# Half tiles of a mixture-of-experts kernel: 128 instead of 64 columns as weights in the second layer

## The chip, the cores and the metric

One core of a Trainium2 chip runs the whole kernel. The metric is the device time of one execution in microseconds (us).

## The reference

Four sequences of 1024 tokens with 256 features go through a gated cross attention (16 heads, 77 keys) and then through a gated mixture of experts; both are added to the residual. The change is in the second part, which is in essence:

```python
xf = layernorm(x).reshape(-1, 256)                 # 4096 tokens
probs = softmax(xf @ w_router)                     # 8 experts
topk_w, topk_idx = top_k(probs, 2)                 # each token goes to two experts
h = gelu(xf @ w1[e] + b1[e])                       # 256 -> 1024
y = h @ w2[e] + b2[e]                              # 1024 -> 256
out = x + tanh(g_ffn) * sum_over_chosen(topk_w * y)
```

## The kernel before

After the attention the rows (token, expert) lie sorted by expert in DRAM, and are worked off in 46 tiles: 25 full tiles of 256 rows (numbers 0 to 24), 14 small tiles of 128 rows (25 to 38) and 7 half tiles of 64 rows (39 to 45). A half tile holds at most 64 rows of one expert.

Each operand is split into a high and a low part in float16. `first_small` computes the first layer of a small or half tile: for one block c of 128 hidden units (there are 8) six matmuls, whose weights are 128 columns of w1 and whose moving side is the tile's rows (128, or 64 in a half tile). ScalarE applies the gelu (L1001) and VectorE splits the result into `small_h_hi` (L1308, in the profile the tile `prob`) and `small_h_lo` (L1310, `v_area`). For a half tile both write only the first 64 of the 128 columns of each block. `second_small` (L1793) then computes the second layer the other way round: the weights are the columns of the hidden rows, block c, and w2 moves through: 512 columns (high and low part side by side) for `small_h_hi`, 256 columns for `small_h_lo`, all 16 matmuls of a tile summed in one PSUM bank `Y`. VectorE adds bias, low part and share (L1322, L1326, L1329, on the first 64 partitions for a half tile), and GpSimd adds the rows to the output in DRAM with an indirect DMA (L856, `scatter_small`), which first waits until the one of the tile before has landed.

The order on each engine is written out by hand. In step j TensorE does, for c from 0 to 7, `first_small(j, c)` and then `second_small(j-1, c)`. In the steps 44 and 45 (`ahead`) two second-layer blocks follow each of the first four first-layer blocks, and the last four first-layer blocks stand alone; step 46 has only the second layer of tile 45. The second layer of half tiles stands in the steps 40 to 46. The expert's number is a register, so each matmul group also needs register instructions in TensorE's own queue (named PEldq in the rows), among the waits for semaphores (`ready`, L112).

Of the kernel before, what the change touches and what calls it, by code (L numbers as in the profile page):

```python
# [30 lines left out]
P = 128  # L31
# [74 lines left out]
def ready(eng, sem, item, per=1, part=None):  # L106


    value = item * per + (per if part is None else part)
    if isinstance(value, int) and value <= 0:  # L110
        return
    eng.wait_ge(sem, value)  # L112
# [374 lines left out]
def small_rows_of(tile):  # L487

    return HALF if tile >= MAX_TILES - HALF_TILES else P
# [18 lines left out]
def main_phase(nc, t, k, out, routed):  # L508
# [9 lines left out]
    Y = [NORM, PROJ]  # L518
# [3 lines left out]
    with ExitStack() as ctx:  # L522
# [170 lines left out]
        with nc.Block() as block:  # L693
# [890 lines left out]
            def _(pe):  # L1584
# [199 lines left out]
                        mm.then_inc(hid_ps, 1)  # L1784

                def second_small(t, e, c):
                    p, rows = t % 2, small_rows_of(t)
                    if c == 0:
                        ready(pe, y_bias, t - 2, SB)
                    if c % PER == 0:  # L1790
                        ready(pe, h_lo_sb, t, HID_BANKS, c // PER + 1)
                    for n, (h, width) in enumerate(((small_h_hi, 2 * D), (small_h_lo, D))):
                        mm = pe.matmul(Y[p][0:rows, 0:width], h[p][:, c * P:c * P + rows],  # L1793
                                       k.w2[:, bass.ds(e, 1), c].rearrange("p a i n -> p (a i n)")[:, 0:width],
                                       start=(c == 0 and n == 0), stop=(c == HC - 1 and n == 1), skip_group_check=True)
                    if c == HC - 1:
                        mm.then_inc(y_ps, 1)
# [3 lines left out]
                def step(m, par):  # L1801
                    j, mj, pj = item(m, par, 0)
                    if tile_exists(j):
                        e = expert(pe, j)
                        for q in range(HID_BANKS):
                            first_layer(j, mj, pj, e, q)
                            if q == 1:
                                small_experts(pe, experts, j, 0, 2)
                    elif isinstance(j, int):
                        for c in range(HC):  # L1810
                            if small_exists(j):
                                first_small(j, experts[j], c)
                            ahead = MAX_TILES - 2 <= j < MAX_TILES
                            if small_exists(j - 1) and not ahead:
                                second_small(j - 1, experts[j - 1], c)
                            if ahead and c < HC // 2:
                                second_small(j - 1, experts[j - 1], 2 * c)
                                second_small(j - 1, experts[j - 1], 2 * c + 1)
                    j, mj, pj = item(m, par, -1)
                    if tile_exists(j):  # L1820
                        e = expert(pe, j)
                        for b in range(SB):
                            second_layer(j, e, pj, b)
                            if b == 0 and isinstance(j, int):
                                small_experts(pe, experts, j + 1, 1, 2)
# [223 lines left out]
```

## Time and profile before

| | us |
|---|---|
| median of three runs | 651.38 (650.56 to 651.53) |
| the profiled execution | 654.88 |
| its span in the profile | 653.1 |
| TensorE matmul busy | 634.4 |
| VectorE busy | 453.9 |
| ScalarE busy | 331.1 |

The span is the time from the first to the last instruction in the trace; the profiled execution's own time is 1.8 us more. Matmuls overlap in their pipeline, so that the distance between the starts of two tells what one costs, and not its duration. The granted clock is given as a share of 2.4 GHz.

### The profile page before, as it was taken

How to read it: one execution, taken by the hardware profiler on the slowest of the kernel's cores; microseconds unless marked ns; L12 is line 12 of the kernel's file. 1: busy time of each engine (PE TensorE's matmuls, PEld its weight loads, DVE VectorE, ACT ScalarE, POOL GpSimd, SP SyncE). 2: the span in 40 equal slices, each digit the busy share in tenths (PEclk: the TensorE clock that was granted, in tenths of full speed). 3: DMA queues.
4: the chain of work that ended last, by engine and by line, in shares of the span. 5: the costliest groups of instructions: out<-in, count | busy, mean ns of one | idle time of the engine just before them, and what ended most of it. 6: DMA issues, size and time to landing. Idle time of an engine off the chain costs nothing.

```text
span 653.1 us, 20962 instructions
## 1 busy us (share of the span) xinstructions
PE 634.4 (97%) x6637; PEld 555.1 (85%) x6638; DVE 453.9 (70%) x1320; ACT 331.1 (51%) x741; POOL 309.7 (47%) x420
## 2 busy tenths in 40 slices
PE   7899999999999999999999999999999999999994
PEld 6699999999999989898888888888888888887552
DVE  5667888888888897789765646555564647777653
ACT  3757787877887786723242423333242324444331
POOL 6423367777777644776442323334242433333332
PEclk9979999999999999999999999999999999999998
DMA  6143354445555437423853333333333343433211
GB/s 207 39 130 116 127 171 158 156 155 160 160 170 166 132 131 213 101 77 75 200 76 60 50 49 49 51 51 59 56 47 59 43 55 55 52 56 42 35 19 13
DMA packets 86469, 62.43 MB, mean 96 GB/s; under 512 B 49249, under 2 KB 82087, under 8 KB 86247
## 3 DMA queue, kind: packets, MB, share of 16 engines
q1 hardware_dynamic: 73279, 43.47, 24.8%
q0 software_dynamic: 12992, 17.68, 15.7%
q8 instruction: 58, 0.95, 0.6%
q14 instruction: 36, 0.29, 0.2%
q10 hardware_dynamic: 104, 0.04, 0.0%
HBM read 28.07 MB, written 24.17 MB: 80 GB/s over the span
## 4 chain that ended last, share of the span: by engine, by line
PE 56%; DVE 1%; issue 1%; DMA 0%; POOLq 0%; ACT 0%; DVEq 0%; ACTq 0%
PE banks L1760 20%; PE banks L1743 19%; PE banks L1793 9%; PE banks L1779 7%; DMA out_dram<-prob_t,meta 0%; PE banks L1713 0%; POOLq L693 0%; DVE prob L1276 0%; DVE prob_t L1294 0%; DVE v_area L1278 0%; DVE prob L1308 0%; DVE v_area L1310 0%; PE banks L1680 0%; DVE prob_t L1298 0%; DVE prob_t L1326 0%
## 5 line engine op out<-in xcount | busy, mean ns | idle before, releaser
L991 ACT ACTIVATE stage<-banks,bias_t 128x256 f32<-128x256 f32 x200 | 83.9, 471 | 166.9 <-PE banks L1743 160.1
L1760 PE MATMUL banks<-w,prob 128*128 x800 | 132.4, 273 | 0.6 <-DVE v_area L1310 0.6
L1743 PE MATMUL banks<-x_t,w_hi 128*128 128x256 f16 x800 | 132.6, 273 | 0.1
L870 POOL DMA_INDIRECT out_dram<-prob_t,meta x46 | 75.6, 1644 | 100.2 <-DVE prob_t L1298 86.0
L1760 PE MATMUL banks<-w,v_area 128*128 x400 | 109.0, 273 | 0.0
L1743 PE MATMUL banks<-x_t,w_lo 128*128 128x256 f16 x400 | 109.0, 273 | 0.0
L1760 PEld LDWEIGHTS banks<-w,prob 128*128 128x128 f16 x800 | 78.2, 98 | 9.8 <-issue 0.8
L1743 PEld LDWEIGHTS banks<-x_t,w_hi 128*128 x800 | 78.1, 98 | 9.3 <-issue 0.2
L1001 ACT ACTIVATE stage<-banks,bias_t 128x128 f32<-128x128 f32 (+1 forms) x168 | 49.5, 346 | 71.0 <-PE banks L1779 70.8
L832 POOL DMA_INDIRECT routed<-row,pos x64 | 70.7, 1104 | 27.9 <-issue 14.6
L1672 PE MATMUL banks<-v_area,prob_t 128*128 128x34 f32 (+1 forms) x640 | 78.0, 279 | 0.3 <-DVE attn L1125 0.3
L1672 PEld LDWEIGHTS banks<-v_area,prob_t 128*128 128x128 f32 x640 | 74.7, 193 | 4.2 <-DVE attn L1125 0.5
L1779 PEld LDWEIGHTS banks<-x_t,w_hi 128*128 x672 | 50.8, 98 | 26.9 <-issue 12.4
L1278 DVE TENSOR_TENSOR v_area<-stage,prob 128x512 f16<-128x512 f32 x100 | 69.5, 695 | 3.4
L1294 DVE SCALAR_TENSOR_TENSOR prob_t<-banks,arena 128x256 f32<-128x256 f32 x50 | 21.0, 421 | 69.6 <-PE banks L1760 68.0
L856 POOL DMA_INDIRECT out_dram<-prob_t,meta x21 | 32.3, 1539 | 71.1 <-DVE prob_t L1329 61.8
L1779 PE MATMUL banks<-x_t,w_hi 128*128 128x128 f16 (+1 forms) x672 | 65.9, 211 | 0.0
L1793 PE MATMUL banks<-w,prob 128*128 (+1 forms) x168 | 63.9, 385 | 0.2
L1106 DVE TENSOR_REDUCE top<-prob 128x16 f32<-128x1232 f32 x32 | 45.8, 1431 | 22.2 <-ACT prob L910 22.2
L1779 PE MATMUL banks<-x_t,w_lo 128*128 128x128 f16 (+1 forms) x336 | 58.4, 210 | 0.0
L1276 DVE CAST prob<-stage 128x512 f16<-128x512 f32 x100 | 43.6, 436 | 15.6 <-ACT stage L991 13.8
L1653 PE MATMUL banks<-ident,prob 128*128 128x128 f32 x320 | 51.8, 277 | 0.1
(262 smaller groups left out, 1250.2 us busy)
## 6 DMA issues: line engine op xcount, KB each, us to landing
stage<-in_L_ffn_w_dram SPq DMA_DIRECT2D x32, 512.0 KB, 4.1
x_in<-in_x_dram SPq DMA_DIRECT2D x16, 256.0 KB, 4.0
x_res<-in_x_dram SPq DMA_DIRECT2D x16, 256.0 KB, 4.1
out_dram<-x_res SPq DMA_DIRECT2D x16, 256.0 KB, 2.7
routed<-turned SPq DMA_DIRECT2D x9, 265.0 KB, 3.8
out_dram<-prob_t,meta POOLq DMA_INDIRECT x67, 3.8
routed<-row,pos POOLq DMA_INDIRECT x64, 3.3
arena<-in_L_ffn_b_dram SPq DMA_DIRECT2D x1, 1024.0 KB, 5.8
```

The source lines that it names most:

```text
L832: pool.indirect_dma_start(routed[:, :], bass.IndirectOffsetOnAxis(ap=pos[:, held, tile, choice:choice + 1], axis=0), row[:, held, tile], N ...
L870: pool.indirect_dma_start(out[:, :], bass.IndirectOffsetOnAxis(ap=meta_of(j, pj)[:, b, E:E + 1].bitcast(U32), axis=0), y[:, pj, b], None, ...
L991: ins = act.activation(hid[:, c], H[:, q, c % PER * SLOTS:(c % PER + 1) * SLOTS], ACT.Gelu_apprx_tanh, bias=k.bias_t[:, bass.ds(e * HC + c ...
L1001: ins = act.activation(small_part(hid_flat, q)[:, c * P:c * P + n], H[:, q, c * P:c * P + n], ACT.Gelu_apprx_tanh, bias=k.bias_t[:, bass.d ...
L1106: dve.tensor_reduce(top_part(i, 0), prob[:, i % 2, 0:SCORES].rearrange("p (h k) -> p h k", k=KEYS), AX.X, ALU.max).then_inc(top_sb, 1)
L1278: dve.tensor_tensor(h_lo[:, pj, part], hid[:, part], h_hi[:, pj, part], ALU.subtract)\
L1653: pe.matmul(T[:, g, c * P:(c + 1) * P], prob[:, i % 2, (first + c) * P:(first + c + 1) * P], k.ident[:], is_transpose=True, start=(c == 0) ...
L1672: mm = pe.matmul(V[:, first * VW:(first + n) * VW], prob_t[:, c, :], k.v_rows[:, b, c, 0:n * VW], start=(c == 0), stop=(c == PCH - 1), ski ...
L1743: mm = pe.matmul(H[:, q, c % PER * SLOTS:(c % PER + 1) * SLOTS], w[:, bass.ds(e, 1), i, c * P:(c + 1) * P].rearrange("p a n -> p (a n)"), ...
L1760: mm = pe.matmul(Y[pj][:, b * D:(b + 1) * D], h[:, pj, c, b * P:(b + 1) * P], w[:, bass.ds(e, 1), c, :].rearrange("p a n -> p (a n)"), sta ...
L1779: mm = pe.matmul(H[:, q, c % PER * P:c % PER * P + rows], w[:, bass.ds(e, 1), i, c * P:(c + 1) * P].rearrange("p a n -> p (a n)"), x[:, i] ...
L1793: mm = pe.matmul(Y[p][0:rows, 0:width], h[p][:, c * P:c * P + rows], k.w2[:, bass.ds(e, 1), c].rearrange("p a i n -> p (a i n)")[:, 0:widt ...
```

## The change

The second layer of a half tile takes all 128 columns of block c of `small_h_hi` and `small_h_lo` as weights, where it took the first 64, and writes all 128 partitions of `Y[p]`, where it wrote the first 64. The upper 64 columns of a block are what an earlier tile left in the buffer; their results land in the upper 64 partitions of `Y[p]` and nobody reads them. Nothing else differs: for full small tiles `rows` was 128 already.

```diff
                 def second_small(t, e, c):
-                    p, rows = t % 2, small_rows_of(t)
+                    p = t % 2
                     if c == 0:
                         ready(pe, y_bias, t - 2, SB)
                     if c % PER == 0:
                         ready(pe, h_lo_sb, t, HID_BANKS, c // PER + 1)
                     for n, (h, width) in enumerate(((small_h_hi, 2 * D), (small_h_lo, D))):
-                        mm = pe.matmul(Y[p][0:rows, 0:width], h[p][:, c * P:c * P + rows],
+                        mm = pe.matmul(Y[p][:, 0:width], h[p][:, c * P:(c + 1) * P],
                                        k.w2[:, bass.ds(e, 1), c].rearrange("p a i n -> p (a i n)")[:, 0:width],
                                        start=(c == 0 and n == 0), stop=(c == HC - 1 and n == 1), skip_group_check=True)
```

## Rows read from the trace of the kernel before

**Rows 1.** The page: busy time of each engine, and the chain that ended last by engine.
```profile
PE 634.4 (97%) x6637; PEld 555.1 (85%) x6638; DVE 453.9 (70%) x1320; ACT 331.1 (51%) x741; POOL 309.7 (47%) x420
...
PE 56%; DVE 1%; issue 1%; DMA 0%; POOLq 0%; ACT 0%; DVEq 0%; ACTq 0%
```

**Rows 2.** Groups by form, TensorE's matmuls: busy us, mean ns | idle before.
```profile
L1793 PE MATMUL banks<-w,prob 128*64 x56 | 21.5, 397 | 0.2
```

**Rows 3.** Groups by form, TensorE's weight loads from 585 to 620 us.
```profile
L1793 PEld LDWEIGHTS banks<-w,v_area 128*128 128x128 f16 x35 | 3.4, 98 | 0.0
L1793 PEld LDWEIGHTS banks<-w,v_area 128*64 128x64 f16 x18 | 2.0, 109 | 0.0
```

**Rows 4.** Timeline of TensorE, step 39 (start us, duration us): second-layer blocks 1 and 2.
```profile
603.13 0.38 PE L1793 MATMUL banks<-w,prob 128*128 x1
...
603.63 0.38 PE L1793 MATMUL banks<-w,prob 128*128 x1
```

**Rows 5.** Timeline of TensorE, step 40: second-layer blocks 0 and 1.
```profile
607.36 0.40 PE L1793 MATMUL banks<-w,prob 128*64 x1
...
608.08 0.40 PE L1793 MATMUL banks<-w,prob 128*64 x1
```

**Rows 6.** Timeline of TensorE, late in step 39: second-layer blocks 5 and 6.
```profile
605.27 0.39 PE L1793 MATMUL banks<-w,prob 128*128 x1
...
605.87 0.39 PE L1793 MATMUL banks<-w,prob 128*128 x1
```

**Rows 7.** Waits that stand alone in TensorE's queue, in four windows: count, ns, first to last start.
```profile
L112 PEldq EVENT_SEMAPHORE  x7: 51/51/51, 601.3 to 617.2; - x7
...
L112 PEldq EVENT_SEMAPHORE  x5: 51/51/51, 617.2 to 628.8; - x5
...
L112 PEldq EVENT_SEMAPHORE  x3: 51/51/51, 628.8 to 635.2; - x3
...
L112 PEldq EVENT_SEMAPHORE  x3: 51/51/51, 635.2 to 640.7; - x3
```

**Rows 8.** Timeline of TensorE, steps 44 to 46.
```profile
630.50 0.40 PE L1793 MATMUL banks<-w,prob 128*64 x1
...
631.55 0.40 PE L1793 MATMUL banks<-w,prob 128*64 x1
...
635.98 0.40 PE L1793 MATMUL banks<-w,prob 128*64 x1
...
638.85 0.23 PE L1779 MATMUL banks<-x_t,w_hi 128*128 128x64 f16 x2
...
640.89 0.40 PE L1793 MATMUL banks<-w,prob 128*64 x1
...
643.59 0.27 PE L1793 MATMUL banks<-w,v_area 128*64 x1
```

**Rows 9.** Timelines of VectorE and GpSimd at the end, and one link of the chain.
```profile
641.37 0.40 DVE L1329 TENSOR_SCALAR prob_t<-prob_t,meta,gates 64x256 f32<-64x256 f32 x1
...
645.02 0.40 DVE L1329 TENSOR_SCALAR prob_t<-prob_t,meta,gates 64x256 f32<-64x256 f32 x1
...
637.08 1.49 POOL L856 DMA_INDIRECT out_dram<-prob_t,meta  x1 [2.24 <-DVE prob_t L1329]
...
642.52 1.49 POOL L856 DMA_INDIRECT out_dram<-prob_t,meta  x1 [3.75 <-DVE prob_t L1329]
...
646.45 1.43 POOL L856 DMA_INDIRECT out_dram<-prob_t,meta  x1 [2.44 <-DMA out_dram<-prob_t,meta]
...
642.52 3.15 DMA out_dram<-prob_t,meta
```

**Rows 10.** Windows: length, busy us (x instructions) by engine, granted clock, DMA share, GB/s.
```profile
607.36:613.14 5.78, 5.78 (x64) 2.93 (x65) 3.19 (x11) 2.08 (x8) 2.29 (x4) 1.00 0.34 41
...
604.95:607.36 2.41, 2.34 (x33) 1.69 (x30) 1.64 (x8) 1.04 (x4) 1.42 (x2) 1.00 0.11 20
...
34.00:36.00 2.00, 2.00 (x7) 1.71 (x7) 1.85 (x4) 0.28 (x1) 0.00 (x0) 0.50 0.55 192
```

## The prediction

> **What bounds the kernel now.** I read the page first: TensorE is busy for 634.4 of 653.1 us, no other engine for more than 453.9, and TensorE has by far the largest part of the chain that ended last [rows 1]. So what the change does on TensorE's path counts, and only there. The change touches one instruction shape: the second-layer matmuls with 64 columns of weights. The groups by form give 56 of those with 512 moving columns [rows 2]; there are as many with 256, so 112 matmuls and 112 weight loads, in seven tiles of eight blocks.
>
> What such a matmul costs is not its 397 ns, since matmuls overlap; I take the distance between starts from the timeline. The trace holds a fair pair. In step 39 the first layer is already that of a half tile (64 moving columns) while the second layer is still that of tile 38, with 128 columns of weights: from block to block TensorE takes 603.63 - 603.13 = 0.50 us [rows 4]. In step 40 only the width of the second layer's weights differs, and a block takes 608.08 - 607.36 = 0.72 us [rows 5]. Both blocks stream the same columns: 6 x 64 + 512 + 256 = 1152, which is 0.48 us at 2.4 GHz, the granted clock of the stretch (1.00) [rows 10]. The 0.22 us between them come once a block, where the queue of matmuls goes from 128-wide weights to 64-wide and back. The weight loads themselves hardly differ: 98 ns for 128 columns, 109 for 64 [rows 3]. I read it as loads that are not hidden behind the running matmul when the width of the array in use changes.
>
> But 0.50 us is not what TensorE can keep up. Later in step 39, with nothing but 128-wide weights, blocks come at 605.87 - 605.27 = 0.60 us [rows 6]: the matmuls wait for TensorE's own instruction queue, which has to decode 16 loads and matmuls and five register instructions per block. How fast that queue is by itself is seen at the waits at each step's beginning (two that stand alone per step): seven of them (the first row) from 601.3 to 617.2 us, which is three steps, so 15.9 / 3 = 5.3 us a step [rows 7]. In this stretch the array runs at three speeds (0.50, starved, 0.72) and the queue at one, so 5.3 us is the queue's own time. In the next two steps (the second row) it takes (628.8 - 617.2) / 2 = 5.8 us [rows 7], which is the array's time, 8 x 0.72 [rows 5]: by then the queue has run ahead and is full. So the bound of the steps 40 to 43 is the array now at 5.8, and would be the queue at 5.3.
>
> **The change part by part.**
>
> Steps 40 to 43. The array's need falls from 5.78 to 8 x 0.50 = 4.0 us a step, the queue's stays 5.3. The queue now begins step 44 at 628.8. If it is never held up, it gets there at 617.2 + 2 x 5.3 = 627.8: 1.0 us earlier. (The steps 40 and 41 it did at its own speed already. The array, which lagged behind it by about 1 us at the end, follows it closely afterwards; that lag comes back as part of the next term and isn't counted twice, since I follow the queue.)
>
> Step 44 (two second-layer blocks behind each of four first-layer ones). The array takes 631.55 - 630.50 = 1.05 us for such a group [rows 8] and would take 0.83. The queue takes 635.2 - 628.8 = 6.4 us for the step, and for step 45, which has the same instructions (the last two rows), 640.7 - 635.2 = 5.5 us [rows 7]. The difference is the time in which it was held by the full array in step 44: 0.9 us goes. Sum at the start of step 45: 1.0 + 0.9 = 1.9 us. The first second-layer matmul there moves from 635.98 to about 634.1.
>
> Step 45. From 635.98 to 640.89 [rows 8] the queue sets the length already; at both ends the matmuls come as soon as they are decoded. I take 0 for the step as a whole; at most 0.3 us, if the full queue holds it up in the middle. Inside it the array lags by up to 1 us and then catches up; this lag goes. The first-layer block 3 of tile 45 (now 638.85) moves by 1.9 + 3 x 0.22 = 2.5 us. This matters, for from there the chain goes over the gelu, VectorE's split and its finish of tile 44 to the scatter of tile 44 at 642.52 [rows 9]: 3.7 us that stay. So that scatter goes to 640.0.
>
> Step 46. The last second layer starts at 640.89 - 1.9 = 639.0. Now its last matmul starts 2.70 us later [rows 8]; eight blocks of 768 columns need 7 x 0.32 + 0.22 = 2.46, and the rest is a wait for VectorE's split, which moves by 2.5 and mostly vanishes: 0.2 us. So the last rows are ready at 645.42 - 2.1 = 643.3. In the pair before, the scatter came 642.52 - 641.77 = 0.75 us after VectorE's last operation [rows 9], so 644.05 for the last one. Its other condition is the landing of tile 44's: the two scatters stand 646.45 - 642.52 = 3.93 us apart, 3.15 of it the transfer [rows 9], so 643.9. The later of the two is 644.05, against 646.45 now: 2.4 us earlier. The scatter of tile 43 (637.08) must leave by 640.0 - 3.93 = 636.1 for this, 1.0 us earlier than now, and its inputs come at least 1.9 earlier. What follows the last scatter does not change.
>
> The cost that is added: 112 loads twice as wide. At 98 ns for the wide one [rows 3] they lie behind matmuls of 0.11 and 0.21 us of array time, as they do in step 39 [rows 4]. From below, 112 x (98 - 109) ns = -1.2 us if load durations counted in full; from above the 8.8 us of rival (c). Hidden loads cost nothing and their effect on the changeover is already in the 0.50, so I take 0. The instructions are the same in number, ScalarE, VectorE and the transfers do the same work.
>
> One rule speaks against this. The Trainium skill (TensorE: Matmul & The Clock Gate, LDWEIGHTS) says that a load's time goes with its columns, columns / 1.2 in ns, so 128 columns would take twice as long as 64. The same page's Weight-path perf modes says that the fast load is on only when there are 128 weights and the type isn't float32, which would take it from the 64-wide load alone. The rows agree with neither in full, 98 ns against 109, but they exclude the doubling [rows 3]. The same page (Wait — 56ns, not 53.3ns?) gives about 62 ns of decode for a matmul; by that a step of 64 matmuls would need an estimated 4.0 us of the queue and not 5.3, and the change would give more (the second rival). The trace disagrees with it as a price of the whole step: 5.3 us / 64 is 83 ns.
>
> **Forecast.** The profiled execution had 654.88 us; without 2.4 it is 652.5. The runs shown have a median of 651.38, 3.5 us below the profiled one, and nothing says that the gain would be another there: 651.38 - 2.4 = 649.0.
>
> **The rivals.**
>
> (a) The gain stops at the queue sooner (11%). In step 44 what holds the queue isn't the array but something that stays, so that only the 1.0 us of the steps 40 to 43 arrives at the end: 650.4. For it: the queue's time varies from block to block, and a quarter of a microsecond a step is enough. Against it: the same instructions took 5.5 us one step later.
>
> (b) The queue isn't a bound (4%). Then the steps 40 to 43 give 5.78 - 4.0 = 1.78 each, 7.1 us, and with 4 x 0.83 + 4 x 0.16 = 4.0 (384 columns are 0.16 us) step 44 gives 635.98 - 630.50 - 4.0 = 1.5 and step 45 gives 640.89 - 635.98 - 4.0 = 0.9 [rows 8]: 9.5 us, less some 0.3 for the scatters, which cannot follow each other faster than 3.93. 642.2. Against it: 0.60 us a block at 605 us.
>
> (c) Slower (3%). The wide load does cost by its columns wherever it isn't covered: at each change of weights in the half tiles it would take 0.109 us more than now, twice a block, while the 0.22 that I expect to get back are the price of the changeover and stay, since the first layer's moving side is still 64 wide. 40 groups x 0.22 = 8.8 us more: 660. The array's own gain of 0.22 is gone when each of the two loads takes 0.11 us more, at about 0.22 us a load; below that the change can only gain less. The rows give 98 ns for just that place.
>
> (d) A slower clock (1%). Where TensorE has gaps its clock may fall; 34 to 36 us shows the lower level, 0.50 [rows 10]. At 1.2 GHz a block takes 0.96 us, 8 x 0.24 = 1.9 us more a step than now, about 12 us over the stage: 663. Against it: 604.95 to 607.36, where the queue starves the array just as it would then, has 2.34 of 2.41 us busy and a clock of 1.00 [rows 10].
>
> (e) Nothing changes, because the 0.22 us are due to something else in the half tiles' step, such as the 64-wide rows moved (3%): 651.4. Step 39 moves the same 64.
>
> **How the numbers follow.** My own forecast has 78%. Its terms: 1.0 (0.8 to 1.3, from 5.3 us read to 0.1), 0.9 (0.5 to 1.1), 0 to 0.3 in step 45, 0.5 at the end (0 to 0.7): 1.3 to 3.4, and the median of three runs moves by some 0.5. That is 647.7 to 650.3. With rival (a) I take the range to 650.6. A difference of 0.2%, 1.3 us, is about what a measurement of this kernel can tell from none, so faster is below 650.1. Faster: 74 of my 78, 2 of (a)'s 11 and (b)'s 4: 0.80. Same: 0.15. Slower: (c), (d) and what I haven't thought of: 0.05.
>
> **What would show it.** The profile after should have all L1793 groups with 128*128 and none with 128*64. Blocks in the steps 40 to 43 at 0.60 to 0.66 us with idle time before them put down to "issue", and two standing waits per step 5.3 us apart; if they are 4.0 apart (b) is right, if 5.8 (e). The second-layer block 0 of step 44 near 628.6 instead of 630.50, of step 45 near 634.1, of step 46 near 639.0. The last scatter near 644.05, put down to VectorE or to the DMA within 0.2 us of each other. Wide loads near 98 ns; at twice that (c) is right. A granted clock of 1.00 up to 641 us; less is (d).

## The result and the profile after

The changed kernel takes 651.15 us (median of 20 runs, 648.2 to 653.35); the kernel before, run beside it and also 20 times, 653.0 (650.56 to 655.14). The ratio is 0.9965, 95% interval 0.9953 to 0.9977: 2.3 us less, between 1.5 and 3.1 (the two medians by themselves differ by 1.85). The forecast of the difference was 2.4 us, the forecast of the time 649.0, which is 2.2 us too low and outside its range of 647.7 to 650.6.

The profiled execution took 650.33 us, its span is 648.5. First the page of the changed kernel (busy time of each engine) and the second layer's group among those by form: busy us, mean ns | idle before.

```profile
PE 632.0 (97%) x6637; PEld 558.4 (86%) x6638; DVE 454.9 (70%) x1320; ACT 330.8 (51%) x741; POOL 309.6 (48%) x420
...
L1793 PE MATMUL banks<-w,prob 128*128 x168 | 63.2, 381 | 0.4
```

TensorE is busy for 2.4 us less [rows 1], with the same instructions, and the 56 matmuls with 64 columns [rows 2] stand among 168 with 128. The time from block to block is in the timeline of TensorE in step 40 (start us, duration us), which answers to [rows 5]:

```profile
605.56 0.39 PE L1793 MATMUL banks<-w,prob 128*128 x1
...
606.16 0.39 PE L1793 MATMUL banks<-w,prob 128*128 x1
...
606.78 0.39 PE L1793 MATMUL banks<-w,prob 128*128 x1
...
607.42 0.39 PE L1793 MATMUL banks<-w,prob 128*128 x1
```

0.60, 0.62 and 0.64 us a block in place of 0.72: not the 0.50 of which the array is capable [rows 4], but what the queue had shown when it starved the array [rows 6]. The waits that stand alone in TensorE's queue give the length of steps. First the kernel before, from the beginning of step 40 to that of step 44, then the changed one over the same four steps, over step 44 and over step 45; compare with [rows 7]:

```profile
L112 PEldq EVENT_SEMAPHORE  x9: 51/51/51, 606.5 to 628.8; - x9
```

```profile
L112 PEldq EVENT_SEMAPHORE  x9: 51/51/51, 604.7 to 625.8; - x9
...
L112 PEldq EVENT_SEMAPHORE  x3: 51/51/51, 625.8 to 631.2; - x3
...
L112 PEldq EVENT_SEMAPHORE  x3: 51/51/51, 631.2 to 636.5; - x3
```

The steps 40 to 43 take 21.1 us in place of 22.3, step 44 takes 5.4 in place of 6.4, step 45 takes 5.3 in place of 5.5: 2.4 us. The end in the timelines of TensorE, VectorE and GpSimd and in the chain, for [rows 8, 9]:

```profile
626.71 0.39 PE L1793 MATMUL banks<-w,prob 128*128 x1
...
631.96 0.39 PE L1793 MATMUL banks<-w,prob 128*128 x1
...
636.67 0.39 PE L1793 MATMUL banks<-w,prob 128*128 x1
...
639.16 0.27 PE L1793 MATMUL banks<-w,v_area 128*128 x1
...
640.60 0.40 DVE L1329 TENSOR_SCALAR prob_t<-prob_t,meta,gates 64x256 f32<-64x256 f32 x1
...
637.94 1.49 POOL L856 DMA_INDIRECT out_dram<-prob_t,meta  x1 [3.23 <-DVE prob_t L1329]
...
641.97 1.43 POOL L856 DMA_INDIRECT out_dram<-prob_t,meta  x1 [2.54 <-DMA out_dram<-prob_t,meta]
...
637.94 3.25 DMA out_dram<-prob_t,meta
```

From the beginning of step 40 to the last scatter it is 641.97 - 604.7 = 37.3 us, before 646.45 - 606.5 = 39.9: 2.6 us are the change's. The two spans differ by 4.6. Of the other 2.0 us, 606.5 - 604.7 = 1.8 were there before step 40 began, where the two kernels are the same, and have nothing to do with the change; they are the subject of the last experiment. In what follows I compare the traces by such lengths within the stage, which are the same to 0.1 us in the two traces of the kernel before, and give the ratio of the times beside them.

### The profile page after: what moved, and what is told of

It reads as the page before. It is cut to its first block, busy times and chain, and to the rows that moved or that the text cites. A ratio compares the mean times of both kernels' runs of the same rounds, so it can differ in the third digit from the quotient of the medians.

```text
span 648.5 us, 20962 instructions
## 1 busy us (share of the span) xinstructions
PE 632.0 (97%) x6637; PEld 558.4 (86%) x6638; DVE 454.9 (70%) x1320; ACT 330.8 (51%) x741; POOL 309.6 (48%) x420
## 4 chain that ended last, share of the span: by engine, by line
PE 92%; DMA 1%; DVE 1%; issue 1%; POOLq 0%; ACT 0%; SPq 0%; DVEq 0%
PE banks L1760 20%; PE banks L1743 20%; PE banks L1672 11%; PE banks L1793 9%; PE banks L1779 7%; PE banks L1653 5%; PE banks L1699 4%; PE banks L1850 4%; PE banks L1680 3%; PE banks L1658 3%; PE banks L1612 2%; PE banks L1713 2%; DMA x_t<-routed 1%; DMA out_dram<-prob_t,meta 1%; PE banks L1640 0%
## 5 line engine op out<-in xcount | busy, mean ns | idle before, releaser
L1743 PE MATMUL banks<-x_t,w_hi 128*128 128x256 f16 x800 | 134.2, 275 | 0.3 <-DMA x_t<-routed 0.3
L1760 PE MATMUL banks<-w,prob 128*128 x800 | 132.4, 273 | 0.5 <-DVE v_area L1310 0.5
L1743 PE MATMUL banks<-x_t,w_lo 128*128 128x256 f16 x400 | 109.8, 274 | 0.0
L1743 PEld LDWEIGHTS banks<-x_t,w_hi 128*128 x800 | 78.6, 99 | 10.0 <-issue 0.4
L1779 PEld LDWEIGHTS banks<-x_t,w_hi 128*128 x672 | 54.3, 98 | 20.4 <-issue 0.3
L1793 PE MATMUL banks<-w,prob 128*128 x168 | 63.2, 381 | 0.4
L1779 PE MATMUL banks<-x_t,w_lo 128*128 128x128 f16 (+1 forms) x336 | 60.0, 210 | 0.0
L1276 DVE CAST prob<-stage 128x512 f16<-128x512 f32 x100 | 43.9, 439 | 15.6 <-ACT stage L991 13.8
```

The lines of the kernel that those rows point to most:

```text
L1743: mm = pe.matmul(H[:, q, c % PER * SLOTS:(c % PER + 1) * SLOTS], w[:, bass.ds(e, 1), i, c * P:(c + 1) * P].rearrange("p a n -> p (a n)"), ...
L1760: mm = pe.matmul(Y[pj][:, b * D:(b + 1) * D], h[:, pj, c, b * P:(b + 1) * P], w[:, bass.ds(e, 1), c, :].rearrange("p a n -> p (a n)"), sta ...
L1779: mm = pe.matmul(H[:, q, c % PER * P:c % PER * P + rows], w[:, bass.ds(e, 1), i, c * P:(c + 1) * P].rearrange("p a n -> p (a n)"), x[:, i] ...
L1793: mm = pe.matmul(Y[p][:, 0:width], h[p][:, c * P:(c + 1) * P], k.w2[:, bass.ds(e, 1), c].rearrange("p a i n -> p (a i n)")[:, 0:width], st ...
```

## The experiments

"Stage" is the time from the beginning of step 40 to the last scatter, "four steps" that of the steps 40 to 43. A changeover is a place where TensorE goes from weights of one width to weights of another; a block has two of them, there and back. A group of step 44 or 45 is one first-layer block with the two second-layer blocks behind it.

| kernel | four steps, us | stage, us | ratio to before (95%) |
|---|---|---|---|
| before | 22.3 | 39.9 | 1 |
| changed | 21.1 | 37.3 | 0.9965 (0.9953 to 0.9977) |
| e1, pairs of blocks, 64 wide | 21.2 | 38.1 | 0.9957 (0.9941 to 0.9974) |
| e2, 96 wide | 21.2 | 37.3 | 0.9952 (0.9928 to 0.9976) |
| e5, 72 wide | 21.2 | 37.2 | 0.9969 (0.9949 to 0.9989) |
| e14, 65 wide | 21.2 | 37.1 | 0.9975 (0.9952 to 0.9998) |
| e15, only the second matmul 64 wide | 22.4 | 43.1 | 1.0049 (1.0024 to 1.0073) |
| e3, before with 256 moving columns less | 21.2 | 37.1 | 0.9947 (0.9931 to 0.9964) |
| e4, changed with 256 moving columns less | 21.2 | 36.9 | 0.9957 (0.9943 to 0.9972) |
| e7, changed with one empty instruction a block | 21.2 | 37.2 | 0.9954 (0.9934 to 0.9974) |
| e8, changed with 4 loads and matmuls fewer | 21.1 | 43.9 | 1.0067 (1.0042 to 1.0091) |
| e12, changed with a sixth address | 25.4 | 43.3 | 1.0057 (1.0033 to 1.0082) |
| e9, changed with a fixed place for w2 | 17.2 | 32.8 | 0.9921 (0.9894 to 0.9949) |
| e10, changed with all places fixed | 15.9 | 33.6 | 0.9900 (0.9870 to 0.9930) |
| e11, e10 with 256 moving columns less | 13.6 | 33.1 | 0.9887 (0.9859 to 0.9914) |
| e13, w2 copied to a fixed place | 23.1 | 40.7 | 1.0009 (0.9983 to 1.0035) |
| e6, before again | 22.3 | 39.9 | 0.9989 (0.9968 to 1.0009) |

### Is it the changeover, and where does it begin?

e1 keeps 64 columns and halves the changeovers in the steps 40 to 43:

```diff
-                                second_small(j - 1, experts[j - 1], c)
+                                if small_rows_of(j - 1) != HALF:
+                                    second_small(j - 1, experts[j - 1], c)
+                                elif c % 2:
+                                    second_small(j - 1, experts[j - 1], c - 1)
+                                    second_small(j - 1, experts[j - 1], c)
```

> The kernel before, weights of half tiles 64 wide, but in the steps 40 to 43 two first-layer blocks are followed by their two second-layer blocks, so that the array changes its width 4 times there and back per step instead of 8. My theory (0.22 us per changeover there and back, and a queue that needs 5.3 us a step): the array needs 8 x 0.50 + 4 x 0.22 = 4.9 us a step, which is less than the queue, so the steps 40 to 43 take 5.3 us and begin step 44 1.0 to 1.2 us earlier than before; steps 44 to 46 are unchanged but for a full queue in step 44, so the whole gains 0.5 to 1.3 us. Rival (each 64-wide matmul costs 0.11 us more, wherever it stands): the steps stay at 5.8 us and the time does not change.

The four steps come down to the queue's 21.2 us with every matmul still 64 wide, so it isn't the matmul that costs. The stage is 1.8 us shorter, more than my 0.5 to 1.3: step 44 also gained, which I had not counted in full.

Step 46, which has nothing but second-layer blocks, says the same without any change. In the kernel before all its matmuls are 64 wide and a block takes 641.56 - 641.24 = 0.32 us, as with 128 columns. The rows are of TensorE's timeline, and of that of its weight loads (PEld):

```profile
641.24 0.38 PE L1793 MATMUL banks<-w,prob 128*64 x1
...
641.56 0.38 PE L1793 MATMUL banks<-w,prob 128*64 x1
...
641.45 0.11 PEld L1793 LDWEIGHTS banks<-w,prob 128*64 128x64 f16 x1
```

The load for the matmul at 641.56 starts at 641.45, while the one before it still has the array.

e15 makes only the second matmul of a block 64 wide, with as many changeovers as before:

```diff
-                        mm = pe.matmul(Y[p][0:rows, 0:width], h[p][:, c * P:c * P + rows],
+                        full = P if n == 0 else rows
+                        mm = pe.matmul(Y[p][0:full, 0:width], h[p][:, c * P:c * P + full],
```

> The kernel before, but the first of the two second-layer matmuls of a block has 128 columns of weights and only the second one 64, so the width still changes once there and back per block. If the cost is one of each changeover: 0.72 us a block in the steps 40 to 43 and the time of before. If it belongs to the matmuls that are 64 wide: half of it, 0.61 us, so the queue's 5.3 us a step.

Timeline of TensorE in e15 at the beginning of step 42 (start us, duration us):

```profile
616.45 0.38 PE L1794 MATMUL banks<-w,prob 128*128 x1
616.76 0.30 PE L1794 MATMUL banks<-w,v_area 128*64 x1
616.99 0.23 PE L1779 MATMUL banks<-x_t,w_hi 128*128 128x64 f16 x2
...
617.17 0.38 PE L1794 MATMUL banks<-w,prob 128*128 x1
```

617.17 - 616.45 = 0.72, the same as with both matmuls narrow [rows 5]. Here one sees the price: the 64-wide matmul starts 0.31 us after a matmul of 512 columns (0.21 of array time), the next 128-wide one 0.23 us after 256 columns (0.11). Each change of the width costs 0.10 to 0.12 us. I had expected the time of before; it is 1.0049 of it, and the stage 3.2 us longer. The four steps are as before (22.4), but where second-layer blocks follow each other this kernel changes the width more often: twice as often in the steps 44 and 45 (8 more there and back), and in step 46 once a block instead of not at all (7 more). 15 x 0.22 = 3.3 us. Step 46 in e15, again with the loads:

```profile
642.40 0.39 PE L1794 MATMUL banks<-w,prob 128*128 x1
642.72 0.30 PE L1794 MATMUL banks<-w,v_area 128*64 x1
642.95 0.39 PE L1794 MATMUL banks<-w,prob 128*128 x1
...
642.72 0.11 PEld L1794 LDWEIGHTS banks<-w,v_area 128*64 128x64 f16 x1 [0.23 <-issue]
642.95 0.10 PEld L1794 LDWEIGHTS banks<-w,prob 128*128 128x128 f16 x1
```

A block takes 0.55 us in place of 0.32, with the same columns. And where the width changes, the load is shown at the start of its own matmul and no longer ahead of it. That is the load that isn't hidden, of which the prediction spoke; why it isn't started earlier no run tells.

e2, e5 and e14 ask for the width at which it begins (the edit of e2; the others have 72 and 65 there):

```diff
-                    p, rows = t % 2, small_rows_of(t)
+                    p, rows = t % 2, small_rows_of(t) * 3 // 2 if small_rows_of(t) == HALF else P
```

> The kernel before with 96 instead of 64 columns as weights in the half tiles' second layer. If the cost comes from leaving the full width of the array (my theory), 96 columns cost the same as 64: a second-layer block every 0.72 us in the steps 40 to 43, weight loads of 107 to 110 ns, and the time of before within 0.2%. Rival: the cost goes with the columns that are missing, then a block takes about 0.61 us, the queue is the bound at 5.3 us a step and the time is that of the changed kernel, 0.35% less than before.

> The kernel before with 72 instead of 64 columns as weights in the half tiles' second layer. 96 columns cost next to nothing where I expected the full 0.22 us a block, so the cost goes either with a split of the array at 64 columns (then 72 is as cheap as 96: 0.84 to 0.86 us a group in step 44, the queue's 5.3 us a step in the steps 40 to 43) or with the missing columns (then 72 costs 7/8 of 64's 0.22 us: 1.02 us a group in step 44 and 5.6 us a step).

> The kernel before with 65 instead of 64 columns as weights in the half tiles' second layer. If the array is split for weights of 64 columns or fewer, 65 behaves like 72 and 96: 0.84 to 0.86 us for a group of step 44, 5.3 us a step, no exposed load on the way back to 128. If the cost falls gradually with the columns, 1.04 us a group and 5.7 us a step.

The first second-layer block of two groups of step 44 in e14, 65 wide:

```profile
627.80 0.38 PE L1793 MATMUL banks<-w,prob 128*65 x1
...
628.63 0.38 PE L1793 MATMUL banks<-w,prob 128*65 x1
```

0.83 us a group, as I had worked out for 128 columns, against 1.05 with 64 [rows 8]. With 96 and 72 a group took 0.83 to 0.86 us. So my expectation of e2 was wrong: it is not any width short of 128 that costs, but one of 64; between 64 and 65 all of it is gone. The missing columns have no part in it, and neither has the length of the load: 107 to 110 ns with 64 columns, 110 to 113 with 65. Widths under 64 were not tried. The load of 96 columns took 121 to 123 ns, longer than either 98 or 109 [rows 3], and the four steps and the stage got no slower by it.

### What is the bound after the change?

e3 and e4 leave the product of the high hidden part with the low part of w2 out of the half tiles, 0.107 us of array a block, once from the kernel before and once from the changed one:

```diff
-                    for n, (h, width) in enumerate(((small_h_hi, 2 * D), (small_h_lo, D))):
+                    for n, (h, width) in enumerate(((small_h_hi, D if small_rows_of(t) == HALF else 2 * D), (small_h_lo, D))):
```

> The kernel before, but the half tiles' second layer leaves out the product of the high hidden part with the low part of w2: the moving side is 256 columns instead of 512. That takes 0.107 us of array time out of each of 56 blocks. My theory: the array's step falls from 0.72 to 0.61 us a block, 4.9 us a step, and the queue becomes the bound at 5.3; the steps 40 to 44 gain as with 128 columns, and all in all 2.0 to 3.2 us, since the last step has 8 x 0.107 = 0.9 us less of the array as well. Rival (no queue bound): 56 x 0.107 = 6.0 us.

> The changed kernel with the same part left out (256 moving columns instead of 512 in the half tiles' second layer). My theory: in the steps 40 to 43 the array would now need 0.39 us a block, but the queue holds them at 5.3 us a step, as in the changed kernel: nothing gained there, and only 0.5 to 1.0 us in the last step, so 0.43 to 0.5% less than before in place of 0.35%. Rival (the array is the bound in the changed kernel): the steps fall by 8 x 0.107 = 0.86 us each and the time by 5 us more.

In the kernel before the cut brings the four steps to 21.2 us, and in the changed one, which has them there already, it brings nothing. The array is the bound before and not after. The gain at the end of e4 was 0.4 us, less than I expected, because the last scatter waits for the landing of the one before, 3.93 us behind it.

The bound is TensorE's queue. But of what? I had named "16 loads and matmuls and five register instructions". e7 adds an empty instruction to each block:

```diff
+                            if small_exists(j - 1) and small_rows_of(j - 1) == HALF and not ahead:
+                                pe.nop(nofuse=True)
```

> The changed kernel with one empty instruction more in TensorE's queue for each block of the steps 40 to 43 (32 in all). If the queue is the bound there (my theory), each step gets longer by 8 times what such an instruction takes: about 0.05 us, 0.4 us a step, 1.6 us in all. If the array or something else is the bound, the steps stay at 5.3 us.

Nothing: 21.2 us, where I had expected 1.6 us more. This is weak evidence, for the trace has no row of the empty instruction (20962 instructions, as many as in that of the changed kernel); so no row shows what it did in the queue. e8 takes two matmuls and two loads out of each block:

```diff
+                            for w, x, out_at in ((k.w1_hi, both[:, i], at.rearrange("p (s n) -> p s n", s=2)),
+                                                 (k.w1_lo, hi[:, i], at[:, 0:rows])):
...
+                    dve.tensor_tensor(to, bank[:, :, 0], low, ALU.add).then_inc(folded, 1)
```

> The changed kernel, but the first layer of a half tile sends the tile's high and low rows through w1_hi in one matmul of 128 columns (into the two halves of the block's 128 columns), so a block has 4 instead of 6 first-layer matmuls and as many loads less; ScalarE copies the low part out, VectorE adds the two. Same columns in the array. If the queue is the bound (my theory), a step falls from 5.3 to about 8 x 0.56 = 4.5 us, unless VectorE, which then has 4.3 us to do in it, holds it at 4.5 to 4.9; the steps 40 to 45 gain 2.5 to 4.5 us against the changed kernel, of which up to 1 us is given back at the end, since the hidden rows of the last tile are ready later. If it is not the bound: nothing gained, and the 1 us lost.

The same waits in TensorE's queue, in e8:

```profile
L112 PEldq EVENT_SEMAPHORE  x9: 51/51/51, 605.0 to 626.1; - x9
```

Again 21.1 us, with 12 instead of 16 loads and matmuls, and not the 18 or so (4.5 a step) that I had expected. So the queue does not pay by the load or matmul, and this part of my reasoning falls; that the queue was the bound stands. (The kernel as a whole lost 6.6 us in the stage, all of it after step 43: there TensorE sat idle for 5.4 us in its waits for VectorE's split; that the longer way of each hidden part, over ScalarE, VectorE and ScalarE again, is the reason I take from the code, no run tells it.) What e8 kept are the five instructions that make an address from the register of the expert's number. In the timeline of e4, where the array has less to do, they can be seen as a beat:

```profile
612.49 0.28 PE L1793 MATMUL banks<-w,prob 128*128 x1
...
612.72 0.23 PE L1779 MATMUL banks<-x_t,w_hi 128*128 128x64 f16 x2
612.83 0.19 PE L1779 MATMUL banks<-x_t,w_lo 128*128 128x64 f16 x1
612.96 0.23 PE L1779 MATMUL banks<-x_t,w_hi 128*128 128x64 f16 x2
613.07 0.19 PE L1779 MATMUL banks<-x_t,w_lo 128*128 128x64 f16 x1
```

In the first layer each new address begins a row, and the rows start 0.11 to 0.13 us apart, whether one or two matmuls of 64 columns follow the address (0.03 us of array each). The second layer's address has two matmuls of 256 columns behind it and 0.23 us, which here is the array's time (0.21). This is a reading of one stretch; the test is to change the number of addresses. e12 adds a sixth address, e9 takes one away, e10 takes all five:

```diff
# e12
+                                       k.w2[:, bass.ds(e, 1), c].rearrange("p a i n -> p (a i n)")[:, D:2 * D]
+                                       if n == 1 and small_rows_of(t) == HALF else
# e9 (and in e10 the same for w1)
-                                       k.w2[:, bass.ds(e, 1), c] ...
+                                       k.w2[:, slice(3, 4) if small_rows_of(t) == HALF else bass.ds(e, 1), c] ...
```

> The changed kernel, but in the half tiles' second layer the low hidden part is multiplied with the low part of w2 instead of the high one, which needs a second address from a register in each block (a sixth register instruction; the result lacks a small term). New theory: 0.12 us more a block, 0.9 to 1.0 us a step, 6.2 us a step in the steps 40 to 43 and 4 to 6 us more in all. Rival (a register instruction costs its own 32 to 46 ns): 0.26 to 0.37 us a step, 1.5 to 2 us in all.

> The changed kernel, but the second layer of a half tile always takes w2 of expert 3, whose place is known beforehand, so that its register instruction (one of five per block) is gone; the results of the half tiles are another expert's. New theory: what TensorE's queue needs in the steps 40 to 43 isn't the decoding of 16 loads and matmuls, but about 0.12 us for each new address that is made from a register. Then a block takes 4 x 0.12 = 0.48 to 0.54 us and a step 4.0 to 4.5 us in place of 5.3; 4 to 6 us less in all. Rival (all instructions count, 26 ns for a load or matmul and 46 for a register instruction): 5.3 - 8 x 0.046 = 4.9 us a step, 2 us less in all.

> The changed kernel with both layers of the half tiles on expert 3, no register instruction left in a half tile's block (the block of step 39 to 44; the results are another expert's). New theory: the array is the bound, 0.50 us a block, 4.0 us a step; steps 40 to 45 together 8 to 9 us shorter than in the changed kernel, less what the scatters, which come at least 3.9 us apart, take back. Rival (decoding of 16 loads and matmuls at 26 ns): 0.42 us, so also 4.0; the next kernel tells the two apart.

> As the kernel with both layers on expert 3, and the half tiles' second layer also leaves out the high hidden part times the low part of w2 (256 moving columns in place of 512). The array needs 0.39 us a block. If the queue decodes loads and matmuls fast (new theory), a step takes 8 x 0.39 = 3.1 us, as far as the scatters (3.9 us apart) and the loads let it; if 16 instructions take 0.42 us, it takes 3.4.

The waits over the steps 40 to 43 in e12, e9, e10 and e11, one fence each:

```profile
L112 PEldq EVENT_SEMAPHORE  x9: 51/51/51, 605.3 to 630.7; - x9
```

```profile
L112 PEldq EVENT_SEMAPHORE  x9: 51/51/51, 603.7 to 620.9; - x9
```

```profile
L112 PEldq EVENT_SEMAPHORE  x9: 51/51/51, 606.5 to 622.4; - x9
```

```profile
L112 PEldq EVENT_SEMAPHORE  x9: 51/51/51, 606.5 to 620.1; - x9
```

Per block (four steps have 32): six addresses 25.4 / 32 = 0.79 us, five 0.66, four 17.2 / 32 = 0.54, none 0.50, which is the array. That is 0.12 to 0.13 us for an address, far from the 32 to 46 ns for which its instruction is shown; the rival of e12 would have had 5.6 to 5.7 us a step in it, and there were 6.35. e8 tells the address from the matmuls that use it: it has 6 such matmuls a block, as e9 has, but five addresses and not four, and takes 21.1 us and not 17.2. e11 comes to 0.42 a block over the four steps; its longest step, the last of the four, waited for VectorE, and in the steps before it the blocks came every 0.39 us, which is the array's time:

```profile
612.26 0.27 PE L1794 MATMUL banks<-w,prob 128*128 128x256 f16 x1
...
612.65 0.27 PE L1794 MATMUL banks<-w,prob 128*128 128x256 f16 x1
```

So 16 loads and matmuls without an address of this kind need no more than 0.39 us, which is below the rival's 0.42, if barely; their own price was not reached.

In e10 and e11 the stage doesn't follow the steps. It is 33.6 and 33.1 us, more than e9's 32.8. (Part of that is where the stage begins: in e10 and e11 step 39, whose first layer is already that of a half tile, is shorter as well. From the beginning of step 39 to the last scatter it is 38.1 us in e9, 37.5 in e10 and 37.1 in e11.) The steps 40 to 45 of e10 are 6.6 us shorter than in the changed kernel, not 8 to 9 as expected. The scatters are the bound there; GpSimd's timeline in e10:

```profile
632.23 1.44 POOL L856 DMA_INDIRECT out_dram<-prob_t,meta  x1 [2.10 <-DMA out_dram<-prob_t,meta]
636.11 1.44 POOL L856 DMA_INDIRECT out_dram<-prob_t,meta  x1 [2.23 <-DMA out_dram<-prob_t,meta]
640.08 1.43 POOL L856 DMA_INDIRECT out_dram<-prob_t,meta  x1 [2.53 <-DMA out_dram<-prob_t,meta]
```

They come 3.9 us apart, each waiting for the landing of the last.

### A version that keeps everything

e13 leaves nothing out: a DMA copies w2 of each half tile's expert (1 MB) to one of three fixed places, two steps ahead.

```diff
+                def bring_w2(t):
+                    n = (t - FIRST_HALF) % SETS
+                    ready(sp, y_ps, t - 3)
+                    e = sp.value_load(k.expert_of[0:1, t:t + 1], min_val=0, max_val=E - 1)
...
+                        sp.dma_start(part, k.w2[:, bass.ds(e, 1), c:c + blocks].rearrange("p a c i n -> p (a c i n)"))\
+                            .then_inc(w2_here[n], 16)
```

> The changed kernel, but w2 of each half tile's expert is copied by DMA two steps ahead into one of three fixed places (8 KB a partition, in buffers that nobody uses any more), and the second layer reads it there. Nothing is left out. It needs no register instruction for w2. Theory (0.125 us of TensorE's queue for each address made from a register): a step of 4.2 to 4.4 us in the steps 40 to 44 as with expert 3 fixed, 4 to 5.5 us less than before, ratio 0.991 to 0.994; the price is 7 MB more of DMA, which can make the scatters (3.15 us each) later and take back up to 1 us. Rival: the copies land late, then TensorE waits at the head of each step and the gain is below that of the changed kernel.

It wins nothing (1.0009, 0.9983 to 1.0035), where I had expected 0.991 to 0.994. Within most steps the blocks come every 0.50 us, so the address was gone as intended. But the copies and the scatters share the DMA engines. GpSimd's timeline in e13, two rows of its waits (us in total, times, longest), and a window of step 42 (the granted clock is the 0.50):

```profile
633.25 1.45 POOL L881 DMA_INDIRECT out_dram<-prob_t,meta  x1 [3.80 <-DVE prob_t L1354]
639.00 1.44 POOL L881 DMA_INDIRECT out_dram<-prob_t,meta  x1 [4.09 <-DMA out_dram<-prob_t,meta]
...
POOL out_dram L881 <- DMA out_dram<-prob_t,meta: 27.4, 8, 4.1
...
PE banks L1823 <- DMA xn_t<-w: 2.7, 2, 1.9
...
620.00:621.00 1.00, 1.00 (x16) 0.65 (x11) 0.52 (x2) 0.33 (x2) 0.03 (x1) 0.50 0.64 82
```

The scatters stand up to 5.8 us apart in place of 3.9, their landing takes a median of 4.3 us in place of 3.2 in the changed kernel (each from 604 us on), and the copies themselves landed late for TensorE at some tiles, as the rival had it. The late copies can account for what was lost against e9. From the beginning of step 40, TensorE's last matmul comes 37.4 us later in e13 and 29.2 in e9. Of these 8.2 us, TensorE waited 6.5 for copies, and behind a wait of 1.9 us, at the head of the second layer in step 42, its clock fell to 1.2 GHz: three blocks there came 0.96 us apart and one 0.73, which is 1.6 us. How far the scatters made the copies late was not separated; a copy by an engine, or fewer bytes, was not tried. So the changed kernel stays the fastest one with nothing left out, together with e1, e7 and those of 65 to 96 columns, from whose ratios these runs can't tell it (by the stage it is 0.8 us ahead of e1).

### Why was the level wrong?

e6 is the kernel before, run against itself.

> The kernel before once more, against itself. Ratio 1.000 within its interval. The level of a single execution should vary by 4 to 5 us (the kernel before has had 650.5 to 655.7), and if that comes from where the clock falls in the first 50 and around 270 us, the slower executions have the lower mean clock, and the stages from 300 us on have the same length to 0.1 us as in the other trace.

Four steps and stage are those of the first trace to 0.1 us, and the interval of the ratio holds 1. The slower executions do tend to have the lower mean clock: the correlation of the two is -0.81 over its 12 executions and -0.72 over the 31 of the kernel before beside them. So the clock goes with much of the spread, and not with all of it. First and last start of two lines of TensorE, the first one (L1743) at 260 us where the experts begin, the other (L1793) where the small tiles do, and the window from 240 to 300 us (length, busy by engine, granted clock, DMA share, GB/s). In e6:

```profile
L1743 PE MATMUL banks<-x_t,w_hi x800: 270/273/421, 259.0 to 520.2; 128*128 128x256 f16 x160
...
L1793 PE MATMUL banks<-w,prob x168: 379/379/403, 534.6 to 643.8; 128*128 x112, 128*64 x56
...
240.00:300.00 60.00, 57.73 (x538) 52.14 (x537) 45.39 (x182) 32.15 (x71) 37.06 (x54) 0.97 0.44 117
```

And in the first trace of the kernel before:

```profile
L1743 PE MATMUL banks<-x_t,w_hi x800: 269/273/281, 260.7 to 519.7; 128*128 128x256 f16 x160
...
L1793 PE MATMUL banks<-w,prob x168: 379/379/403, 534.1 to 643.4; 128*128 x112, 128*64 x56
...
240.00:300.00 60.00, 58.30 (x562) 53.54 (x562) 47.39 (x189) 33.39 (x72) 38.89 (x58) 1.00 0.44 124
```

Between the two starts lie 275.6 us in e6 and 273.4 in the first trace. Over all seventeen traces it is always one or the other: 273.2 to 273.7 where the clock of the window is 1.00 (before, e2, e3, e5, e7, e9, e12), 275.0 to 276.1 where it is 0.97 (changed and the other nine). The edits of all of them lie behind this stretch. The clock falls to the lower of its two levels (1.2 GHz) for a few microseconds after TensorE had gaps, or it doesn't; in the changed kernel's trace:

```profile
265.00:270.00 5.00, 3.54 (x30) 2.81 (x28) 4.63 (x22) 3.27 (x7) 3.65 (x8) 0.95 0.86 179
270.00:280.00 10.00, 10.00 (x88) 8.59 (x87) 6.14 (x26) 4.25 (x10) 7.57 (x6) 0.86 0.39 103
```

The same happens between 20 and 60 us, where the mean clock is 0.91 in four traces, 0.96 in twelve and 1.00 in one; in the kernel before, the level of 34 to 36 us [rows 10] is that. The experts (L1743) begin at 259.9 us on average in the four and at 258.4 in the twelve. The clock isn't all of it: the one trace with 1.00 there, e7, begins them last of all, at 262.8. With two such places and a start that varies too, single executions of the same kernel spread over 4 to 5 us; how much of that is the clock and how much the start was not separated.

This also explains the 1.8 us between the traces of before and after. The experts begin at 260.7 us in the one and at 257.2 in the other, 3.5 us apart, and the changed kernel's trace, with its clock of 0.97, then gives back about 1.8 of them.

## Why the prediction was right and wrong

- **The bound of the half tiles' steps.** Right: array before at 5.8 us, queue after at 5.3. e1, e3, e4 and e14 show it from both sides.
- **The price of 64 columns.** Right in size (0.22 us a block there and back) and in kind (the changeover), by e1, e15 and step 46 of the kernel before. The load that isn't hidden can be seen in the rows; its reason can't. That it needs 64 columns, and not any width short of 128, I had not foreseen (e2).
- **What the queue spends its time on.** Wrong. It doesn't decode loads and matmuls at a price that matters here; it pays 0.12 to 0.13 us for each address from a register (e8, e9 and e12). The 5.3 us were read from the trace and not made up from this, so the forecast didn't suffer.
- **The load's own price.** Right as hidden: 64, 96 and 128 columns took 109, 123 and 98 ns, and none of these durations decided anything. The Trainium skill (TensorE: Matmul & The Clock Gate, LDWEIGHTS) has 64 columns take half of what 128 take, and the trace disagrees; its section Weight-path perf modes keeps the fast load to 128 columns, and the fall from 123 to 98 ns agrees with that. On the 62 ns of decode for a matmul that the prediction takes from the same page of the Trainium skill, its section has the condition that hardware decode is off, which the prediction leaves out; in e11, 8 matmuls with their loads came every 0.39 us, 49 ns each.
- **Steps 40 to 43.** 1.0 us forecast, 1.2 measured. **Step 44:** 0.9 forecast, 1.0 measured. **Step 45:** 0 to 0.3 forecast, 0.2 measured. **The end:** the last scatter was to come 2.4 us earlier within the stage and came 2.6 earlier; it waits for the landing of the one before, which I had within 0.2 us of VectorE's rows. What is behind step 45 gave 0.2 of this and not the 0.5 that I had added. So there is some luck in the sum: the steps gave 0.5 more than forecast and the end 0.3 less.
- **The second-layer block 0** of the steps 44, 45 and 46 was forecast at 628.6, 634.1 and 639.0 on the clock of the first trace. This trace is 1.8 us ahead when step 40 begins; with these added the measured 626.71, 631.96 and 636.67 are 628.5, 633.8 and 638.5: 0.1, 0.3 and 0.5 us earlier than forecast.
- **Rivals.** (a) would have left step 44 at 6.4 us, it took 5.4. (b) would have had 4.0 us a step. (c) has loads of 98 ns against it, (d) a clock of 1.00 through the stage, (e) the 0.60 a block.
- **The time itself.** Wrong, and the step that failed is "the runs shown have a median of 651.38 [...] 651.38 - 2.4 = 649.0" with the range's term "the median of three runs moves by some 0.5". The median of 20 runs of the kernel before is 653.0, and of later ones 652.8 to 653.7: three runs had lain 1.6 us low. That was bad luck, but within reach: of all choices of three out of those 20 runs, 9% have a median of 651.38 or less, and these medians have a standard deviation of 1.0 us, where I had taken 0.5 (of which the range took only 0.2 to 0.3 at either end). With 653.0 the forecast would have been 650.6, 0.5 us from the measured 651.15. The 0.80 for faster, below 650.1, stood on the same level: the ratio is clear of 1, but the time isn't below 650.1. The warning was there to be seen: the profiled execution of the same kernel took 654.88, 3.5 us above the three, and the window from 34 to 36 us showed its clock at half. I wrote that "nothing says that the gain would be another there", which held for the gain, and took three runs for the level, which they weren't.

## What to carry to other kernels

- Before a narrow matmul is called cheaper, look at what stands beside it: where 128-wide and 64-wide weights alternate, each change costs 0.10 to 0.12 us, more than the whole of a small matmul. Widening to 65 or more removes it, and doing the narrow ones together makes it rarer.
- Find a stretch where the array is lighter and see whether the pace follows; if it doesn't, the queue is the bound, and in this one what was worth removing was addresses made from registers, not matmuls. Moving the work to the DMA cost as much as it won.
- A forecast of a time needs the spread of the time: where one execution differs from the others by more than the effect, give the ratio, and widen the range for the level by that spread.

## What the runs showed of the hardware that I had not expected

- The changeover's price is there with 64 columns of weights and gone with 65: 0.83 us a group with 65, 1.05 with 64. Matmuls of 64 columns among themselves don't pay it: 0.32 us a block in step 46 before, 0.55 in e15, where the widths alternate.
- A new address from a register costs TensorE's queue 0.12 to 0.13 us, while the instruction that makes it is shown with 32 to 46 ns; four loads and matmuls fewer per block change nothing.
- A load of 96 columns takes 121 to 123 ns, of 64 columns 107 to 110, of 128 columns 98.
- Copies of 1 MB a step beside the scatters made these land after 4.3 us in place of 3.2. In the same kernel 1.9 us without work for TensorE were followed by a stretch at 1.2 GHz.
